# A vision block's attention with the scores placed between the rows of the next projection

## The chip, the cores and the metric

The kernel runs on all 8 cores of one Trainium2 chip. Each core takes 2 of 16 images and works alone; there is no exchange between cores. The metric is the time of one launch on the device in microseconds, that of the slowest core. In each core five engines run their own queues of instructions in order: TensorE (matmuls), VectorE (DVE in the profile), ScalarE (ACT), GpSimd (POOL) and SyncE (SP, which issues DMAs). An instruction that must wait holds up all that is queued behind it on its engine.

## The reference, cut to what matters

```python
def token_mixer(...):                  # a diagonal state-space kernel: h (16, 192, 512)
    ...
def attention(x, weight_qkv, weight_proj):   # 4 groups of 4 query heads, one k and one v each, D = 128
    qkv = einsum('bsh,ph->bsp', x, weight_qkv)
    scores = einsum('bsgqd,btgd->bgqst', q, k) / sqrt(128)   # causal
    out = einsum('bgqst,btgd->bsgqd', softmax(scores), v)
    return einsum('bse,he->bsh', out, weight_proj)
def experts(x, router_weight, router_bias, expert_bias):
    scores = softmax(x @ router_weight.T + router_bias)
    w, idx = top_k(scores, 8)
    return x * sum(w) + sum_k w_k * expert_bias[idx_k]
h = token_mixer(...)
h = h + attention(layernorm(h), ...)
return h + experts(layernorm(h), ...)
```

## The kernel before, in words

A core holds 2 sequences of 192 tokens, cut into three tiles of 128: tiles 0 and 1 are the first 128 tokens of each sequence, tile 2 holds the last 64 of both ("the remainder"). After the token mixer the kernel transposes the normalised tiles (tasks XX), projects them, and goes through four groups g of heads. All products of float32 data are made of float16 halves: a high part that ScalarE writes from PSUM (`high_part`) and a low part that VectorE writes behind it (`low_part`), and three matmuls for each product.

The order of the work is written out by hand in `tasks()`, a list of PSUM tiles that pass through a ring of five banks. Every task takes the bank of the task five places ahead of it in the list, and must wait until that one is free: for scores (S) that is when VectorE has made masks and maxima, for all others when their low part is written. The tasks are XX (transposed tiles), A0 and R0 (group 0's five rows of q and k for tiles 0 and 1, and for the remainder), V (values for all groups), and for each group S (scores: for each sequence one tile for the first 128 queries and one for the remainder), A (the five rows of the next group's q and k, 12 matmuls each), T (transposed probabilities, four tiles) and D (attention, four tiles).

In group g TensorE made all four score tiles, then the five rows of the next group, then output tiles of the group before (`output_group`, 12 matmuls each, for each of three token tiles), the transposes, the last output tile and the attention. ScalarE made the exponentials of both sequences, one right behind the other (six instructions each), and then the high parts of the rows. VectorE made masks and maxima of both sequences, the reciprocals of the sums, then the low parts. GpSimd multiplies the probabilities by the reciprocals (`normalise`, three products for each sequence), and the transposes wait for it.

Weights have to be split as well. The q, k, v weights come in numbered pieces (`W_PIECES`), the output weights in eight pieces of two heads (`WP_PIECES`). Their scale needs a bound: squares of the eight output pieces are summed on ScalarE and VectorE, `norm(2)` on VectorE adds them up, `bound(2)` is a matmul with ones on TensorE, and `scale(2)` on VectorE makes the power of two. Tables of the form `SPLIT_AFTER` and `ACT_SQUARES_AFTER` name the task behind which such a step stands.

At the end, for each token tile: the second layernorm's statistics, router logits, top 8 (`route`, `pick`), transposed expert weights (`turn_weights`), the product with the expert biases (`experts`), and the sum (`finish`), which is stored. `keep_busy` makes matmuls whose result nobody reads.

## Time and profile before

| | |
|---|---|
| median of the 2 runs shown | 200.18 us (192.1 to 208.25) |
| the profiled execution | 189.68 us |
| its span, slowest core (core 4) | 187.8 us |
| spans of the eight cores | 183.4 to 187.8 us |
| TensorE busy on core 4 | 160.6 us, 86% |
| VectorE, ScalarE, GpSimd busy | 137.7, 115.4, 53.2 us |
| chain that ended last | TensorE 57%, VectorE 27%, ScalarE 6% |

The span runs from the first to the last instruction of a core; what lies between it and the time of the execution is the launch. Busy shares are averages over stages with different limits; what a stage waits for is read from the instructions in order of time. The granted clock is TensorE's: 1.00 is 2.4 GHz, 0.50 is 1.2 GHz, and a number between them is a stretch with some of each.

### The profile page before, as it was taken

What the parts mean: (1) busy time and instruction counts of PE and PEld (TensorE: products, weight loads), DVE (VectorE), ACT (ScalarE), POOL (GpSimd) and SP (SyncE); (2) the same over time, 40 slices, a digit from 0 to 9 for tenths busy, and PEclk for the clock granted to TensorE, in tenths of its full rate; (3) what the DMA queues carried; (4) which work ended last, traced back from release to release, by engine and by line L of the source; (5) the groups of instructions that cost most, each with busy time, mean ns of one, the idle gap of its engine ahead of it and who ended that gap; (6) DMA issues with size and microseconds to landing.
All of it is one profiled execution on the core that took longest, in us unless ns stands there. A gap on an engine that the chain in (4) does not pass through costs nothing.

```text
span 187.8 us, 3642 instructions; the slowest of 8 cores (183.4 to 187.8 us)
## 1 busy us (share of the span) xinstructions
PE 160.6 (86%) x1359; PEld 104.1 (55%) x1359; DVE 137.7 (73%) x389; ACT 115.4 (61%) x260; POOL 53.2 (28%) x66
## 2 busy tenths in 40 slices
PE   0069579968599978999699999999999999999892
PEld 0016357758588477655276646476564745447550
DVE  2999999999897887895999573475925781746553
ACT  3089868898833394969759933399714694603240
POOL 2710589999400100490000900004300017011100
PEclk9999955599999999999859999999999999999855
DMA  5999980335133996000000000000000000000004
GB/s 87 323 325 318 325 268 4 59 61 110 35 65 48 323 284 265 0 0 0 3 0 0 0 3 0 0 2 5 0 0 0 3 0 0 0 0 0 3 28 139
DMA packets 9569, 14.50 MB, mean 77 GB/s; under 512 B 6928, under 2 KB 7440, under 8 KB 8528
## 3 DMA queue, kind: packets, MB, share of 16 engines
q1 hardware_dynamic: 9296, 14.01, 25.4%
q10 hardware_dynamic: 256, 0.26, 0.6%
q8 instruction: 11, 0.18, 0.4%
q14 instruction: 6, 0.05, 0.1%
HBM read 12.70 MB, written 1.57 MB: 76 GB/s over the span
## 4 chain that ended last, share of the span: by engine, by line
PE 57%; DVE 27%; ACT 6%; issue 5%; POOL 1%; DMA 1%; DVEq 0%; ACTq 0%
PE four L538 21%; PE four L601 12%; PE four L521 8%; ACT P L862 3%; PE four L594 3%; PE four L593 3%; DVE phase L995 3%; DVE w_arena L1058 2%; PE four L589 2%; DVE four L1006 2%; DVE cp_re L983 2%; DVE cp_re L1009 2%; PE four L701 2%; PE four L688 2%; DVE cosine L996 2%
## 5 line engine op out<-in xcount | busy, mean ns | idle before, releaser
L538 PE MATMUL four<-xT,w_arena 128*128 128x384 f16 (+2 forms) x300 | 40.1, 294 | 1.0 <-ACT xT L804 0.8
L538 PEld LDWEIGHTS four<-xT,w_arena 128*128 128x128 f16 x300 | 26.8, 98 | 13.2 <-issue 1.0
L601 PE MATMUL four<-wp_arena,oT 128*128 128x512 f16 x144 | 32.4, 379 | 0.0
L934 POOL TENSOR_TENSOR P<-P,rec 128x512 f32<-128x512 f32 x8 | 9.2, 1151 | 75.9 <-DVE rec L1102 75.9
L862 ACT ACTIVATE P<-P,nmx,alpha 128x128 f32<-128x128 f32 (+1 forms) x48 | 23.8, 497 | 3.1 <-DVE nmx L1098 2.9
L601 PEld LDWEIGHTS four<-wp_arena,oT 128*128 128x128 f16 x144 | 14.0, 98 | 15.5
L1073 DVE SCALAR_TENSOR_TENSOR PT<-four,PT 128x512 f16<-128x512 f32 (+1 forms) x16 | 9.0, 617 | 12.6 <-ACT PT L804 12.6
L460 PE MATMUL four<-cosine,cp_re 64*64 64x64 f32 x192 | 15.0, 263 | 2.6 <-ACT S L762 2.0
L1058 DVE SCALAR_TENSOR_TENSOR w_arena<-w_arena,w_scale 128x1024 f16<-128x1024 f32 (+2 forms) x11 | 16.1, 1472 | 1.3 <-ACT w_arena L774 1.1
L460 PEld LDWEIGHTS four<-cosine,cp_re 64*64 64x64 f32 x192 | 13.3, 164 | 4.5 <-ACT S L762 2.1
L804 ACT ACTIVATE oT<-four 128x512 f16<-128x512 f32 (+1 forms) x16 | 7.8, 494 | 12.2 <-PE four L594 7.1
L804 ACT ACTIVATE PT<-four 128x512 f16<-128x512 f32 (+1 forms) x16 | 7.5, 547 | 12.5 <-PE four L566 12.5
L462 PE MATMUL four<-phase,cp_im 64*64 64x64 f32 x192 | 14.8, 257 | 0.0
L1073 DVE SCALAR_TENSOR_TENSOR oT<-four,oT 128x512 f16<-128x512 f32 (+1 forms) x16 | 8.5, 554 | 7.4 <-ACT oT L804 7.3
L774 ACT ACTIVATE w_arena<-w_arena,w_scale 128x1024 f16<-128x1024 f32 (+2 forms) x11 | 13.2, 1226 | 0.9 <-ACT S L762 0.9
L462 PEld LDWEIGHTS four<-phase,cp_im 64*64 64x64 f32 x192 | 13.4, 172 | 0.0
L921 POOL TENSOR_TENSOR cp_u<-xc,phase 128x512 f32<-128x512 f32 x6 | 9.9, 1653 | 10.8 <-DVE phase L995 10.3
L1094 DVE CUSTOM_DVE_ANT_0 P<-four,cst 128x128 f32<-128x128 f32 (+1 forms) x48 | 11.9, 309 | 1.4 <-PE four L521 1.3
L521 PE MATMUL four<-kT,qT 128*128 128x128 f16 (+1 forms) x144 | 11.7, 249 | 0.7 <-DVE kT L1073 0.7
L928 POOL TENSOR_TENSOR rstd<-rstd,cst 128x1 f32<-128x1 f32 x6 | 3.5, 591 | 29.1 <-DVE rstd L1079 29.1
L804 ACT ACTIVATE qT<-four 128x256 f16<-128x256 f32 (+1 forms) x32 | 8.5, 321 | 5.2 <-PE four L538 5.2
L521 PEld LDWEIGHTS four<-kT,qT 128*128 128x128 f16 x144 | 10.8, 109 | 1.4 <-DVE kT L1073 0.9
(172 smaller groups left out, 315.6 us busy)
## 6 DMA issues: line engine op xcount, KB each, us to landing
wp_arena<-in_wp SPq DMA_DIRECT2D x4, 1024.0 KB, 11.2
w_arena<-in_wq SPq DMA_DIRECT2D x3, 1280.0 KB, 21.3
w_arena<-in_wq SPq DMA_DIRECT2D x1, 2304.0 KB, 13.8
ssm_out<-S SPq DMA_DIRECT2D x10, 64.0 KB, 1.8
H<-ssm_out SPq DMA_DIRECT2D x4, 128.0 KB, 3.0
out<-z SPq DMA_DIRECT2D x2, 256.0 KB, 2.1
tab<-in_phase_constants SPq DMA_DIRECT2D x1, 384.0 KB, 6.5
par<-in_par SPq DMA_DIRECT2D x1, 336.0 KB, 4.4
```

Source lines behind the costliest of these rows:

```text
L460: pe.matmul(o, pair_at(cp_re[rows, n % CP_SLOTS], s).rearrange("p q r -> p (q r)"), pair_at(cosine[rows, sub(n), A_LEN:], s), start=True, ...
L462: mm = pe.matmul(o, pair_at(cp_im[rows, n % CP_SLOTS], s).rearrange("p q r -> p (q r)"), pair_at(phase[rows, sub(n), A_LEN:], s), start=Fa ...
L521: mm = pe.matmul(b, lhs_of(i, l), rhs_of(i, r), start=(i == 0 and c == 0), stop=(last and i == n - 1 and c == 2))
L538: mm = pe.matmul(b[:, 0:cols.stop - cols.start], w_parts[:, row, l, k, :], xT[:, r, k, cols], start=(l + r + k == 0), stop=(r == 1 and k = ...
L601: mm = pe.matmul(acc[j][:, :], oT[:, l, h, j * P:(j + 1) * P], wp[:, g * QPG + h, r, :], start=(g == 0 and h == 0 and c == 0), stop=(g == ...
L774: act.activation(w_parts[:, r0:r1, 0], w_f32[:, r0:r1], ACT.Copy, scale=w_scale[:, 0:1] if r0 < ROWS0 else w_scale[:, 1:2]).then_inc(w_hi, 1)
L804: ins = act.activation(out_, in_of(of(task)), ACT.Copy, scale=scale)
L862: e = act.activation(t, t, ACT.Exp, bias=nmx[:, b2, i:i + 1], scale=alpha[:, min(g, 1):min(g, 1) + 1], accum_out=sums[:, b2, i:i + 1])
L921: pool.tensor_tensor(cp_of(cp_u), x_of(0, n, xc), a_of(phase, n), ALU.mult)
L1058: dve.scalar_tensor_tensor(out=w_parts[:, r0:r1, 1], in0=w_f32[:, r0:r1], scalar=w_scale[:, 0:1] if r0 < ROWS0 else w_scale[:, 1:2], in1=w ...
L1073: ins = dve.scalar_tensor_tensor(out=to, in0=in_of(of(task)), scalar=s, in1=leading, op0=ALU.mult, op1=ALU.subtract)
L1094: ins = dve.tensor_tensor_reduce(o, s, m, 1.0, -3e38, ALU.add, ALU.max, mx[:, b2, c:c + 1])
```

## The change

The scores go between the rows of the next projection: first scores of sequence 0, row 0, its second scores, row 1, first scores of sequence 1, row 2, its second scores, rows 3 and 4. Since rows of the next group are now written while scores of this group are still read, q and k get two buffers (`qTs[:, g % 2]`, `kTs[:, g % 2]`). ScalarE and VectorE follow the same order. One output tile of the group before stands between the rows and the first transposes (two in the last group), one between the first and the second transposes, one between the attention tiles. In group 0 `bound(2)` and the values of tile 2 stand behind the first transposes. Some squares, splits, `norm(2)` and `scale(2)` get other places. XX of tile 2 comes ahead of the second V, and its statistics earlier on VectorE. At the end, tile 0 is finished by ScalarE and GpSimd instead of VectorE and stored under a semaphore of its own, its weights are transposed ahead of tile 2, and one `keep_busy` matmul goes.

```diff
-    out += [("V", 0), ("V", 1), ("XX", 2)] + [("R0", j) for j in range(QPG + 1)]
+    out += [("V", 0), ("XX", 2), ("V", 1)] + [("R0", j) for j in range(QPG + 1)]
...
-        SPLIT_AFTER = {("V", 0): ("rows", 5), ("XX", 2): ("rows", 6), ("T", 0, 3): ("rows", 7), ("V", 2): ("rows", 8),
-                       ("A", 2, 1): ("rows", 9), ("A", 2, 2): ("rows", 10), ("A", 3, 1): ("output", 4), ("A", 3, 2): ("output", 5)}
+        SPLIT_AFTER = {("V", 0): ("rows", 5), ("V", 1): ("rows", 6), ("V", 2): ("rows", 7), ("T", 0, 3): ("rows", 8),
+                       ("T", 1, 3): ("rows", 9), ("D", 1, 1): ("rows", 10), ("T", 2, 3): ("output", 4), ("D", 2, 1): ("output", 5)}
...
             values(0)
+            xx(2)
             values(1)
-            xx(2)
...
             for g in range(NKV):
-                ready(("R0", QPG) if g == 0 else ("A", g, QPG))
-                scores(g)
+                first_scores(g, 0)
                 if g < NKV - 1:
                     pe.wait_ge(w_split, row_end(g + 1))
...
+                next_row(g, 0)
+                rest_scores(g, 0)
+                next_row(g, 1)
+                first_scores(g, 1)
+                next_row(g, 2)
+                rest_scores(g, 1)
+                next_row(g, 3)
+                next_row(g, QPG)
+                if g == 0:
+                    turn_first(g, 0)
+                    bound(2)
+                    values(2)
+                    turn_first(g, 1)
+                    turn_rest(g)
+                    for t in range(2 * BATCH):
+                        attend(g, t)
+                    continue
                 if g == 1:
                     pe.wait_ge(router_centred, 1)
...
+                ready(("D", g - 1, TT))
+                output_group(g - 1, 0)
+                if g == NKV - 1:
+                    output_group(g - 1, 1)
+                turn_first(g, 0)
+                output_group(g - 1, 1 if g < NKV - 1 else 2)
+                turn_first(g, 1)
+                turn_rest(g)
+                attend(g, 0)
+                attend(g, 1)
+                if g < NKV - 1:
+                    output_group(g - 1, 2)
+                attend(g, 2)
+                attend(g, 3)
...
             for g in range(NKV):
+                if g < NKV - 1:
+                    high_parts([("A", g + 1, 0)])
+                exponentials(g, 0)
+                if g < NKV - 1:
+                    high_parts([("A", g + 1, 1), ("A", g + 1, 2)])
+                exponentials(g, 1)
...
-                    if task == ("T", 0, 3):
+                    if task == ("A", 1, QPG):
                         norm(2)
-                    if task == ("D", 0, 1):
+                    if task == ("V", 2):
                         scale(2)
...
             for g in range(NKV):
-                mask_max(g, 0)
-                mask_max(g, 1)
+                mask_max(g, 0, 0)
+                low_next(g, 0)
+                mask_max(g, 0, 1)
+                negate_max(g, 0)
+                if g == 0:
+                    for n in DVE_SQUARES_AFTER_MAX[0]:
+                        square_output_weights(n)
+                low_next(g, 1)
+                mask_max(g, 1, 0)
+                if g < NKV - 1:
+                    reciprocals(g, 0)
+                low_next(g, 2)
+                mask_max(g, 1, 1)
+                negate_max(g, 1)
...
                 for n in SPLIT_BEFORE.get(g, ()):
                     low_output_weights(n)
...
-            for j in range(TT):
+            for j in range(BATCH):
                 root(1, f_var, f_rstd, j)
+            pool.wait_ge(picked, 1)
+            pool.wait_ge(inverted, 1)
+            own(pool.tensor_tensor(small[:, 5, 0:1], small[:, 4, 0:1], small[:, 3, 0:1], ALU.mult))
+            own(pool.tensor_tensor(small[:, 5, 0:1], small[:, 5, 0:1], rstd[:, 1, 1, 0:1], ALU.mult))
+            pool.tensor_scalar(small[:, 6, 0:1], small[:, 5, 0:1], 1.0, None, ALU.add, ALU.bypass)
+            own(pool.tensor_scalar(small[:, 7, 0:1], mv[:, 1, 0, 0:1], small[:, 5, 0:1], -1.0, ALU.mult, ALU.mult))
+            root(1, f_var, f_rstd, TT - 1)
+            own(pool.tensor_scalar(h2[:, 0, :], h2[:, 0, :], small[:, 6, 0:1], small[:, 7, 0:1], ALU.mult, ALU.add))
+            pool.wait_ge(scaled, 1)
+            pool.tensor_tensor(z[:, 0, :], z[:, 0, :], h2[:, 0, :], ALU.add).then_inc(first_made, 1)
```

TensorE in group 0 before, from the scores to the bound. The names are the tensors written and read: `kT,qT` scores, `xT,w_arena` rows, `cst,P` transposes of probabilities, `w_arena,xT` values, `PT,V` attention, `nrm,cst` the bound; `x60` are 60 instructions in a row.

```order
L521 MATMUL four<-kT,qT 128x128 x12
L521 MATMUL four<-kT,qT 128x192 x6
L521 MATMUL four<-kT,qT 128x128 x12
L521 MATMUL four<-kT,qT 128x192 x6
L538 MATMUL four<-xT,w_arena 128x384 x60
L566 MATMUL four<-cst,P 128x128 x8
L571 MATMUL four<-cst,P 128x128 x4
L575 MATMUL four<-cst,P 128x128 x2
L521 MATMUL four<-w_arena,xT 128x512 x12
L589 MATMUL four<-PT,V 128x512 x6
L500 MATMUL four<-nrm,cst 128x1
```

And now:

```order
L528 MATMUL four<-kT,qT 128x128 x12
L545 MATMUL four<-xT,w_arena 128x384 x12
L528 MATMUL four<-kT,qT 128x192 x6
L545 MATMUL four<-xT,w_arena 128x384 x12
L528 MATMUL four<-kT,qT 128x128 x12
L545 MATMUL four<-xT,w_arena 128x384 x12
L528 MATMUL four<-kT,qT 128x192 x6
L545 MATMUL four<-xT,w_arena 128x384 x24
L579 MATMUL four<-cst,P 128x128 x4
L507 MATMUL four<-nrm,cst 128x1
L528 MATMUL four<-w_arena,xT 128x512 x12
L579 MATMUL four<-cst,P 128x128 x4
```

The 60 matmuls of five rows are cut into four pieces between the scores, and the bound, which stood behind the first two attention tiles, now stands behind the first transposes, ahead of the values.

VectorE in group 0 before, from the last square to the low part of V (`qT`, `kT` low parts of rows, `PT` of transposes, `oT,wp_squares` a square, `nrm` is `norm(2)`):

```order
L1052 SCALAR_TENSOR_TENSOR oT,wp_squares<-wp_arena 128x1024
L1073 SCALAR_TENSOR_TENSOR qT<-four,qT 128x2x128
L1073 SCALAR_TENSOR_TENSOR qT<-four,qT 128x2x64
L1073 SCALAR_TENSOR_TENSOR kT<-four,kT 128x2x128
L1073 SCALAR_TENSOR_TENSOR kT<-four,kT 128x2x64
L1073 SCALAR_TENSOR_TENSOR PT<-four,PT 128x4x128 x2
L1073 SCALAR_TENSOR_TENSOR PT<-four,PT 128x8x64
L1073 SCALAR_TENSOR_TENSOR PT<-four,PT 128x256
L1023 TENSOR_REDUCE nrm<-wp_squares 128x1
L1024 TENSOR_SCALAR nrm<-nrm 128x1
L1058 SCALAR_TENSOR_TENSOR w_arena<-w_arena,w_scale 128x2x512
L1073 SCALAR_TENSOR_TENSOR V<-four,V 128x512
```

And now, from the second negation to the low part of V:

```order
L1154 TENSOR_SCALAR nmx<-mx,minus_alpha 128x6
L1107 SCALAR_TENSOR_TENSOR oT,wp_squares<-wp_arena 128x1024 x2
L1158 RECIPROCAL rec<-sums 128x6
L1128 SCALAR_TENSOR_TENSOR qT<-four,qT 128x2x128
L1128 SCALAR_TENSOR_TENSOR qT<-four,qT 128x2x64
L1107 SCALAR_TENSOR_TENSOR oT,wp_squares<-wp_arena 128x1024
L1128 SCALAR_TENSOR_TENSOR kT<-four,kT 128x2x128
L1128 SCALAR_TENSOR_TENSOR kT<-four,kT 128x2x64
L1078 TENSOR_REDUCE nrm<-wp_squares 128x1
L1079 TENSOR_SCALAR nrm<-nrm 128x1
L1128 SCALAR_TENSOR_TENSOR PT<-four,PT 128x4x128
L1128 SCALAR_TENSOR_TENSOR V<-four,V 128x512
```

`norm(2)` moved ahead of all low parts of transposes; the squares and the rest of the rows stand in front of it behind the second negation and reciprocal.

ScalarE in group 1 before, from the pieces of output weights (`wp_arena`) over the exponentials (`P,sums`) to the first row's high part:

```order
L798 ACTIVATE wp_arena<-wp_arena,w_scale 128x2x512 x2
L862 ACTIVATE P,sums<-P,nmx,alpha 128x128 x4
L862 ACTIVATE P,sums<-P,nmx,alpha 128x192 x2
L862 ACTIVATE P,sums<-P,nmx,alpha 128x128 x4
L862 ACTIVATE P,sums<-P,nmx,alpha 128x192 x2
L804 ACTIVATE qT<-four 128x2x128
L804 ACTIVATE qT<-four 128x2x64
```

And now:

```order
L830 ACTIVATE wp_arena<-wp_arena,w_scale 128x2x512 x2
L836 ACTIVATE qT<-four 128x2x128
L836 ACTIVATE qT<-four 128x2x64
L893 ACTIVATE P,sums<-P,nmx,alpha 128x128 x4
L893 ACTIVATE P,sums<-P,nmx,alpha 128x192 x2
L836 ACTIVATE qT<-four 128x2x128
L836 ACTIVATE qT<-four 128x2x64
L836 ACTIVATE qT<-four 128x2x128
L836 ACTIVATE qT<-four 128x2x64
L893 ACTIVATE P,sums<-P,nmx,alpha 128x128 x4
L893 ACTIVATE P,sums<-P,nmx,alpha 128x192 x2
```

One row's high part stands ahead of the exponentials of the first sequence and two between those of the two sequences.

## Rows read from the trace of the kernel before

**Rows 1.** Spans and mean granted clock of the cores
```profile
core 4: 187.8 us, clock 0.918
...
core 7: 183.4 us, clock 0.980
```

**Rows 2.** Core 4 by stretch: busy PE, PEld, DVE, ACT, POOL; clock; DMA
```profile
92.00:100.00 8.00, 8.00 (x51) 5.41 (x51) 7.32 (x35) 4.54 (x10) 0.00 (x0) 0.57 0.01 2
100.00:125.00 25.00, 25.00 (x165) 14.78 (x163) 15.47 (x44) 15.52 (x43) 4.96 (x6) 1.00 0.00 1
```

**Rows 3.** TensorE of core 4, groups 1 to 3: start, us, instruction [idle before]
```profile
122.27 2.50 PE L521 MATMUL four<-kT,qT 128*128 128x128 f16 x36
124.61 9.91 PE L538 MATMUL four<-xT,w_arena 128*128 128x384 f16 x60
134.36 5.34 PE L601 MATMUL four<-wp_arena,oT 128*128 128x512 f16 x24
...
147.51 2.50 PE L521 MATMUL four<-kT,qT 128*128 128x128 f16 x36
```

**Rows 4.** TensorE of core 4 in time, group 0 and, last, group 3
```profile
66.97 3.82 PE L538 MATMUL four<-xT,w_arena 128*128 128x128 f16 x60 [0.83 <-ACT xT L804]
71.48 2.50 PE L521 MATMUL four<-kT,qT 128*128 128x128 f16 x36 [0.70 <-DVE kT L1073]
...
85.56 2.75 PE L521 MATMUL four<-w_arena,xT 128*128 128x512 f16 x12
...
91.66 0.27 PE L593 MATMUL four<-PT,V 128*128 128x256 f16 x1 [1.49 <-DVE V L1073]
...
95.34 4.19 PE L521 MATMUL four<-kT,qT 128*128 128x128 f16 x36
...
158.56 0.66 PE L566 MATMUL four<-cst,P 128*128 128x128 f32 x4 [0.34 <-POOL P L937]
```

**Rows 5.** TensorE of core 7 in time, group 1
```profile
96.44 9.91 PE L538 MATMUL four<-xT,w_arena 128*128 128x384 f16 x60
```

**Rows 6.** ScalarE of core 4 in time, group 0
```profile
74.16 0.49 ACT L862 ACTIVATE P<-P,nmx,alpha 128x128 f32<-128x128 f32 x1 [2.02 <-DVE nmx L1098]
...
77.14 0.48 ACT L862 ACTIVATE P<-P,nmx,alpha 128x128 f32<-128x128 f32 x1
...
80.12 1.38 ACT L804 ACTIVATE qT<-four 128x256 f16<-128x256 f32 x6
...
84.21 1.06 ACT L790 ACTIVATE PT<-wp_arena 128x1024 f32<-128x1024 f32 x1
```

**Rows 7.** VectorE of core 4 in time, groups 0, 1 and 3
```profile
72.37 0.29 DVE L1094 CUSTOM_DVE_ANT_0 P<-four,cst 128x128 f32<-128x128 f32 x1 [0.94 <-PE four L521]
...
74.03 0.28 DVE L1094 CUSTOM_DVE_ANT_0 P<-four,cst 128x128 f32<-128x128 f32 x1
...
75.69 1.22 DVE L1052 SCALAR_TENSOR_TENSOR oT<-wp_arena 128x1024 f32<-128x1024 f32 x1
...
78.67 1.94 DVE L1052 SCALAR_TENSOR_TENSOR oT<-wp_arena 128x1024 f32<-128x1024 f32 x1
...
80.76 1.64 DVE L1073 SCALAR_TENSOR_TENSOR qT<-four,qT 128x256 f16<-128x256 f32 x6
...
94.51 0.15 DVE L1030 TENSOR_SCALAR inv<-four 128x1 int32<-128x1 int32 x1
...
100.74 2.48 DVE L1065 SCALAR_TENSOR_TENSOR wp_arena<-wp_arena,w_scale 128x1024 f16<-128x1024 f32 x2
...
154.10 0.18 DVE L1102 RECIPROCAL rec<-sums 128x6 f32<-128x6 f32 x1
```

**Rows 8.** TensorE of core 4 in time, expert biases at the end
```profile
175.63 1.13 PE L701 MATMUL four<-eb,wT 64*128 64x256 f32 x4 [0.73 <-ACT wT L880]
```

**Rows 9.** GpSimd of core 4 in time, normalising in groups 0 and 1
```profile
79.49 1.59 POOL L936 TENSOR_TENSOR P<-P,rec 128x256 f32<-128x256 f32 x1
...
104.39 0.61 POOL L936 TENSOR_TENSOR P<-P,rec 128x256 f32<-128x256 f32 x1
```

More of the change, by code:

```diff
@@ L430, in _ @@
                 sp.dma_start(wp_f32[:, QPG * c:QPG * (c + 1)], wp_d[:, QPG * c:QPG * (c + 1)]).then_inc(wp_in[c], 16)
-            for j in range(BATCH):
-                sp.wait_ge(out_made, j + 1)
-                sp.dma_start(out[j, 0:S0], z[:, j, :]).then_inc(out_stored, 16)
+            sp.wait_ge(first_made, 1)
+            sp.dma_start(out[0, 0:S0], z[:, 0, :]).then_inc(out_stored, 16)
+            sp.wait_ge(out_made, 1)
+            sp.dma_start(out[1, 0:S0], z[:, 1, :]).then_inc(out_stored, 16)
             store_last(sp, 0)
@@ L561, in turn_probs, with first_scores @@
-            def turn_probs(g):
-                for b2 in range(2):
-                    pe.wait_ge(probs, 2 * g + b2 + 1)
-                    b = take(("T", g, b2))
-                    for h in range(QPG):
-                        mm = pe.transpose(b[:, h * P:(h + 1) * P], P0[:, b2, h, :], ident)
-                    mm.then_inc(full, 1)
+            def first_scores(g, b2):
+                qT, kT = qTs[:, g % 2], kTs[:, g % 2]
+                if b2 == 0:
+                    ready(("A0", QPG) if g == 0 else ("A", g, QPG))
+                b = take(("S", g, b2, 0))
+                for h in range(QPG):
+                    mm = split_product(b[:, h * S0:(h + 1) * S0], 1, lambda t, l: qT[:, l, b2, h * S0:(h + 1) * S0],
+                                       lambda t, r: kT[:, r, b2, 0:S0])
+                mm.then_inc(full, 1)
@@ new lines, in rest_scores @@
+            def rest_scores(g, b2):
+                qT, kT = qTs[:, g % 2], kTs[:, g % 2]
+                if g == 0 and b2 == 0:
+                    ready(("R0", QPG))
+                b = take(("S", g, b2, 1))
+                for r2 in range(2):
+                    at = QPG * S0 + r2 * P
+                    mm = split_product(b[:, r2 * SEQ:(r2 + 1) * SEQ], 1, lambda t, l: qT[:, l, b2, at:at + P],
+                                       lambda t, r: kT[:, r, b2, :])
+                mm.then_inc(full, 1)
@@ L568, in turn_probs, with turn_first, turn_rest @@
+            def turn_first(g, b2):
+                pe.wait_ge(probs, 2 * g + b2 + 1)
+                b = take(("T", g, b2))
+                for h in range(QPG):
+                    mm = pe.transpose(b[:, h * P:(h + 1) * P], P0[:, b2, h, :], ident)
+                mm.then_inc(full, 1)
+            def turn_rest(g):
                 b = take(("T", g, 2))
@@ L666, in _ @@
-                turn_probs(g)
-                if g == 0:
-                    values(2)
-                else:
-                    for j in range(early, TT):
-                        output_group(g - 1, j)
-                for t in range(2 * BATCH):
-                    attend(g, t)
-                    if g == 0 and t == 1:
-                        bound(2)
+                ready(("D", g - 1, TT))
+                output_group(g - 1, 0)
+                if g == NKV - 1:
+                    output_group(g - 1, 1)
@@ L1306, in _ @@
             pick(0)
+            dve.reciprocal(small[:, 3, 0:1], small[:, 1, 0:1]).then_inc(inverted, 1)
             add_tile(2)
```

134 lines of the change are left out of this document (65 added, 69 removed).

## The prediction

> **What bounds the kernel now.** I read the spans of all cores first, then the slowest core stage by stage, then TensorE, ScalarE and VectorE in order of time. Core 4 is the slowest with a span of 187.8 us, core 7 the fastest with 183.4 us [rows 1]; the execution took 189.68 us, 1.88 us more than the span. From about 99.5 us TensorE is gapless through groups 1 and 2: in 100 to 125 us it is busy for all 25.00 us at full clock while VectorE has 15.47 and ScalarE 15.52 [rows 2]. There only TensorE's own work counts, and a group lasts 25.24 us (scores at 122.27, the next at 147.51) [rows 3]. Nothing can be won there by finer interleaving; a new wait of TensorE can only be added.
>
> Waits of TensorE are found in group 0 and at the end. In group 0 the scores start at 71.48 us [rows 4]. V of tile 2 starts at 85.56, and the third attention tile only at 91.66, after 1.49 us for VectorE's low part of V [rows 4]. On core 4 the granted clock is then 0.57 in 92 to 100 us [rows 2]: the scores of group 1, from 95.34, take 4.19 us against 2.50 at full clock [rows 3, 4]. Core 7 made the same waits and kept its clock; its rows of group 1 begin at 96.44 [rows 5], core 4's at 95.34 + 4.19 = 99.5.
>
> **Start of group 0.** The change centres tile 2 earlier, lets its transposition run between two V tiles, and lets the first scores start without the remainder of k. Before, the remainder rows waited 0.83 us for the turned tile 2 (xT) and the scores 0.70 us for k [rows 4]. The turned tile is now there some 0.3 us after TensorE asks, and the scores need a free bank at about 70.25 and no k remainder: 0.83 + 0.70 - 0.3 = 1.2 us before 71.48. All five rows and the scores take 9.75 + 2.34 us as before (124.61 to 134.36 and 122.27 to 124.61) [rows 3], so TensorE is through with them at 82.4, and with the first transposes of probabilities at 82.9 if the probabilities are there: GpSimd then has them since 82.0 to 82.9.
>
> **The new wait in group 0.** In the new order of TensorE, bound(2), a matmul on VectorE's norm(2), stands between the first transposes and V of tile 2. I follow the queues that lead to norm(2). Prices: a projected row 9.75/5 = 1.95 on TensorE; its high part 1.38/3 = 0.46 on ScalarE [rows 6]; its low part 1.64/3 = 0.55 on VectorE [rows 7]; the six exponentials of a sequence 2.98 (74.16 to 77.14) [rows 6]; a square 1.06 and its read on ScalarE, 1.22 on VectorE, so 1.2 on both [rows 6, 7]; the masks of one sequence 1.65 with the negation (72.37 to 74.03), four of them 0.85 [rows 7].
> Row 0 is full at 72.9. High part until 73.55, low part until 74.1; then the second masks and the negation, 74.95. Exponentials of sequence 0 until 78.0. Only behind them stands row 1 on ScalarE (78.4), then square 4 (79.6) and row 2 (80.05). VectorE meanwhile: row 1 low 79.0, first masks of sequence 1 79.85, reciprocal, row 2 low 80.6, second masks and negation 81.4. Exponentials of sequence 1 until 84.45; rows 3 and 4 high until 85.35; square 6 until 86.55. VectorE: row 3 low 85.5, square 7 86.7, row 4 low 87.25, norm(2) 87.55. TensorE, done at 82.9, therefore waits some 4.65 us before it may start V of tile 2, which it began at 85.56 before [rows 4]. Queued behind it are V, the other transposes and all attention tiles, and behind V's low part on VectorE now stand scale(2), output_factor and the centred router weights (1.55 us, eight instructions that begin at 94.51) [rows 7] ahead of the low parts of the transposes.
> At full clock V runs 87.65 to 90.25 and the transposes end at 91.35. ScalarE: V 91.0, weight piece 7 92.0, transposes 92.5 to 93.3. VectorE: V 91.65, scale and router 93.2, piece 7 94.4, low parts of the transposes 95.0 to 95.95. The second attention tile finishes on the first of these and the third on the last; the four end at 97.85. The scores of group 1 then start there and not at 95.34: +2.5 us. If they run at full clock, core 4 gets back 4.19 - 2.34 = 1.85 of it. Together **+0.65**.
>
> **The clock.** Before, an idle stretch of about 2.2 us was followed by the low clock on core 4 [rows 2] and likewise on six others, and not on core 7 [rows 5]. The new idle stretch is twice as long, so I take V (2.59 us of work) to run at 1.2 instead of 2.4 GHz: **+2.6**, with 0 as the other end, since core 7 kept its clock.
> The Trainium skill ("TensorE: Matmul & The Clock Gate", What's actually happening) says that the throttled state is the default and activity releases it. By that rule alone V starts slow everywhere and the sum stays as it is here; by core 7's row an idle stretch need not cost anything, and the sum would be 2.6 us lower.
>
> **Groups 1 and 2.** The first output tile of the group before stands behind all five rows, as it did, and needs two split pieces of output weights. On VectorE they stand behind the negation of sequence 1, as before, but this negation now hangs on two turns between ScalarE and VectorE. From the scores' start: row 0 full 2.65, high 3.3, low 3.85, masks and negation 4.65, exponentials 7.7, row 1 high 8.15, low 8.7, first masks 9.55, reciprocal 9.7, row 2 low 10.25, masks and negation 11.0, the two pieces 2.48 [rows 7]: 13.4. TensorE is there at 2.34 + 9.75 = 12.1 [rows 3]. New wait 1.3 us, once in group 1 and once in group 2: **+2.6**. The lower end is 0, if 1.3 us of hand-overs are shorter than I took them; the upper end comes below under contention.
>
> **Group 3.** Only one of three output tiles now follows the first transposes, where before all three ran ahead of both. The reciprocal of sequence 0 came at 154.10 [rows 7], GpSimd's three products follow for some 2.4 us, to 156.5; two tiles, 5.18 us, from 147.51 + 2.34 end at 155.0 [rows 3]. The wait of 1.5 us replaces the 0.34 us that the second transposes waited [rows 4], and the rest shifts by about **+0.95**.
>
> **Tail.** Tile 0's expert weights are turned before tile 2, so that experts(0) loses its wait of 0.73 us [rows 8] and logits(2) come 0.9 us earlier; the one dummy matmul ahead of experts(1), 0.4 us, goes; tile 0's scaling and sum leave ScalarE's and VectorE's last chain. I take **-1.2**, between -0.4 (the dummy alone) and -1.6. GpSimd's root for tile 2 now stands behind four products of one column; even at the 0.61 us of a whole product [rows 9] they and the root take 3.1 us, less than the logits of tile 2 still need, and the first store moves off SP's end. The second copies of q and k cost no instruction.
>
> **Sum.** +0.65 + 2.6 + 2.6 + 0.95 - 1.2 = +5.6 us; 189.68 + 5.6 = 195.3 us. The median shown, 200.18, lies between two runs of 192.1 and 208.25; the profiled execution is faster than both, and I forecast one that is comparable to it.
>
> **Rivals.**
> 1. The waits come, the clock stays (core 7's behaviour). Without the 2.6 us: 192.7. For it speaks core 7, against it seven cores. Chance 0.22.
> 2. Contention and a second loss of clock. GpSimd's second product took 1.59 us beside VectorE's squares and 0.61 alone [rows 9], the square 1.94 instead of 1.22 [rows 7]. In groups 1 and 2 the first sequence's products would now lie beside the weight pieces: 0.7 us more in each, 0.7 for square 7 ahead of norm(2), and the 2.1 us in which the second attention tile waits could bring slow scores again, 1.85. Up to +4: 199.3, with half of it 197.3. The Trainium skill ("GPSIMD Engine Reference", Key points) states the contention with VectorE instructions of two SBUF inputs, which the weight pieces are; the rows show it for the squares, and no row has it for the pieces, since GpSimd rested beside them. Chance 0.20.
> 3. Not slower: norm(2) comes before TensorE asks. Its place is bound(2), its price 1 us per us. If ScalarE's exponentials follow each other without rows and squares between, norm(2) is done by 82.9, nothing waits, the clock stays: group 1 starts at 93.2, and the sum is -2.15 - 1.85 + 2.6 + 0.95 - 1.2 = -1.65: 188.0. The change breaks even when norm(2) comes some 3 us earlier than my 87.55 and V keeps its clock. Against it: the new order of ScalarE puts two rows and square 4 between the two sequences. Chance 0.10.
>
> **How the numbers follow.** The forecast has 0.48. Two per cent, about what a measurement of this kernel can tell from no change, is 3.8 us: the bounds are 185.9 and 193.5. Slower by more: most of the forecast (0.44), rival 2 (0.20) and a little of rival 1: 0.66. Faster by more: half of rival 3, 0.05. Within: 0.29. The range reaches from 190.5 (rival 1 with all but 0.4 us of the waits of groups 1 and 2 gone) to 198.7 (rival 2 without its last tenths).
>
> **What would show it.** TensorE idle for 4 to 5 us ahead of V of tile 2, ended by norm(2); V's 12 matmuls at over 4 us; in groups 1 and 2 about 1.3 us ahead of the first output tile, ended by a weight piece; in group 3 1.5 us ahead of the first transposes, ended by GpSimd; the first scores near 70.3; and a tail from the last output tile that is 1.2 us shorter. I am wrong if norm(2) ends before 84 us, or if groups 1 and 2 stay at 25.2 us.

## The result and the profile after

The change makes the kernel slower: the ratio of its time to the kernel before is **1.069**, 95% interval 1.062 to 1.076. Its median is 203.31 us in 11 runs, against 192.16 us in ten runs of the kernel before beside it. Forecast were 195.3 us (1.030 of the profiled execution's 189.68), with a range that ended at 198.7: the direction was right, the size much too small. The profiled execution of the changed kernel took 201.79 us, so 12.1 us more than that of before, and all its cores lie within 1.3 us. Ratios compare only runs in which no die was disturbed, so they are not the quotients of the medians, which take all runs, and where a kernel below has no ratio, too few runs were undisturbed and its spans and rows are read instead.

Spans of the changed kernel (to rows 1):

```profile
core 0: 198.8 us, clock 0.919
...
core 7: 199.9 us, clock 0.929
```

TensorE of the changed kernel's slowest core, 7, in order of time (start, busy us, line, operation, count, and in brackets the idle time ahead and what ended it); to rows 3, 4, 5 and 8:

```profile
70.80 0.83 PE L528 MATMUL four<-kT,qT 128*128 128x128 f16 x12 [0.60 <-DVE qT L1128]
...
84.00 0.66 PE L579 MATMUL four<-cst,P 128*128 128x128 f32 x4 [0.96 <-POOL P L982]
89.15 0.59 PE L507 MATMUL four<-nrm,cst 128*128 128x1 f32 x2 [4.49 <-DVE nrm L1079]
89.59 4.48 PE L528 MATMUL four<-w_arena,xT 128*128 128x512 f16 x12
...
96.38 0.59 PE L604 MATMUL four<-PT,V 128*128 128x512 f16 x2 [0.56 <-ACT PT L836]
98.82 0.39 PE L604 MATMUL four<-PT,V 128*128 128x512 f16 x1 [1.86 <-DVE PT L1128]
...
102.49 1.46 PE L528 MATMUL four<-kT,qT 128*128 128x128 f16 x12
103.75 3.61 PE L545 MATMUL four<-xT,w_arena 128*128 128x384 f16 x12
...
119.02 2.75 PE L616 MATMUL four<-wp_arena,oT 128*128 128x512 f16 x12 [2.21 <-DVE wp_arena L1120]
...
132.17 0.84 PE L528 MATMUL four<-kT,qT 128*128 128x128 f16 x12
132.85 2.11 PE L545 MATMUL four<-xT,w_arena 128*128 128x384 f16 x12
...
146.63 4.23 PE L616 MATMUL four<-wp_arena,oT 128*128 128x512 f16 x12 [2.21 <-DVE wp_arena L1120]
...
161.46 2.50 PE L528 MATMUL four<-kT,qT 128*128 128x128 f16 x36
...
170.34 0.66 PE L579 MATMUL four<-cst,P 128*128 128x128 f32 x4 [1.19 <-POOL P L982]
...
178.37 5.35 PE L616 MATMUL four<-wp_arena,oT 128*128 128x512 f16 x24
```

The waits that were forecast are all there: norm(2) ahead of V of tile 2, the second attention tile, a weight piece once in group 1 and once in group 2, GpSimd in group 3. What one row alone does not say is how slow the instructions behind them are. V's twelve matmuls take 4.48 instead of 2.75 us [rows 4]. Behind the second attention wait the first scores of group 1 take 1.46 us, where those of group 2 take 0.84, and row 0 takes 3.61, where a row is 2.11. Behind one of the two weight waits the output tile takes 4.23, not 2.75. The granted clock of these stretches (to rows 2):

```profile
89.00:95.00 6.00, 5.85 (x24) 3.18 (x25) 0.95 (x3) 0.89 (x2) 0.00 (x0) 0.66 0.00 0
100.00:105.00 5.00, 5.00 (x24) 2.59 (x24) 4.31 (x13) 2.79 (x4) 0.00 (x0) 0.50 0.01 3
...
124.00:132.00 8.00, 8.00 (x44) 4.16 (x42) 5.84 (x8) 5.22 (x8) 0.00 (x0) 1.00 0.00 0
...
146.60:150.70 4.10, 4.07 (x13) 1.66 (x14) 1.34 (x5) 1.25 (x6) 1.97 (x3) 0.64 0.00 0
```

From 100 to 105 us TensorE is busy all the time and gets the lower of its two levels throughout (0.50, that is 1.2 GHz). Behind the weight wait of group 2 it gets 0.64, part of the stretch at either level. Three losses of clock, then, where the sum held one. All eight cores have the first two; the third comes in group 1 on cores 0, 1, 2, 4, 5 and 6, in group 2 on cores 3 and 7.

VectorE of the same core in groups 0 and 2 and GpSimd in group 2, to rows 7 and 9:

```profile
86.68 1.49 DVE L1107 SCALAR_TENSOR_TENSOR oT<-wp_arena 128x1024 f32<-128x1024 f32 x1
...
140.60 0.62 DVE L1128 SCALAR_TENSOR_TENSOR qT<-four,qT 128x256 f16<-128x256 f32 x2 [3.58 <-ACT qT L836]
...
143.25 0.63 DVE L1154 TENSOR_SCALAR nmx<-mx,minus_alpha 128x6 f32<-128x6 f32 x1
143.79 2.69 DVE L1120 SCALAR_TENSOR_TENSOR wp_arena<-wp_arena,w_scale 128x1024 f16<-128x1024 f32 x2
```

```profile
142.24 1.04 POOL L979 TENSOR_TENSOR P<-P,rec 128x512 f32<-128x512 f32 x1 [20.59 <-DVE rec L1158]
143.24 0.61 POOL L981 TENSOR_TENSOR P<-P,rec 128x256 f32<-128x256 f32 x1
```

The two weight pieces release TensorE at 146.63, 14.5 us after the scores of the group; the forecast had 13.4. GpSimd's products run beside the negation and the pieces. The negation starts 0.01 us behind the second product and ends with it (143.88 against 143.85).

Start of the last output tiles before, on cores 4 and 0, for the tail:

```profile
163.56 5.35 PE L601 MATMUL four<-wp_arena,oT 128*128 128x512 f16 x24
```

```profile
161.81 5.35 PE L601 MATMUL four<-wp_arena,oT 128*128 128x512 f16 x24
```

Core 0 ended at 184.6 us, so its tail was 22.79 us; core 4's, with a clock loss of its own, 187.8 - 163.56 = 24.24 [rows 1]. After, it is 199.9 - 178.37 = 21.53 us.

| stretch, core 7 after against core 4 before | forecast | measured | the miss |
|---|---|---|---|
| up to the scores of group 1 (95.34 to 102.49) | +5.11 | +7.15 | 0.87 clock in the attention tiles; 1.94 V begins later than worked out; -0.87 V loses less clock (1.73 for 2.6); 0.10 the rest |
| group 1 (26.93 to 29.68) | -0.55 | +2.75 | 2.08 clock (0.59 scores, 1.49 row 0); 0.91 longer weight wait; 0.31 the rest, of which 0.16 is core 4's gain: it was put at 1.85, and by the starts of scores and rows before (95.34 and 99.37, against 2.34) it is 1.69 |
| group 2 (25.24 to 29.29) | +1.30 | +4.05 | 1.68 clock; 0.91 longer weight wait; 0.16 the rest |
| group 3 (16.05 to 16.91) | +0.95 | +0.86 | none |
| tail (24.24 to 21.53) | -1.20 | -2.71 | 1.45 of it core 4's own loss before; 1.26 against core 0 |
| sum | +5.6 | +12.1 | |

### The profile page after: what moved, and what is told of

Same layout as the page of the kernel before. It is cut to its first block, busy times and chain, and to the rows that moved or that the text cites. A ratio compares the mean times of both kernels' runs of the same rounds, so it can differ in the third digit from the quotient of the medians.

```text
span 199.9 us, 3650 instructions; the slowest of 8 cores (198.6 to 199.9 us)
## 1 busy us (share of the span) xinstructions
PE 159.5 (80%) x1358; PEld 101.7 (51%) x1358; DVE 137.8 (69%) x389; ACT 115.5 (58%) x260; POOL 54.3 (27%) x72
## 4 chain that ended last, share of the span: by engine, by line
PE 42%; DVE 38%; ACT 9%; issue 6%; DMA 1%; POOL 1%; DVEq 1%
PE four L616 14%; PE four L545 7%; PE four L528 6%; ACT P L893 6%; DVE P L1148 4%; DVE wp_arena L1120 4%; DVE qT L1128 3%; DVE w_arena L1113 3%; PE four L609 3%; PE four L608 3%; DVE phase L1050 3%; PE four L604 2%; DVE four L1061 2%; DVE cp_re L1038 2%; DVE cp_re L1064 2%
## 5 line engine op out<-in xcount | busy, mean ns | idle before, releaser
L545 PE MATMUL four<-xT,w_arena 128*128 128x384 f16 (+2 forms) x300 | 43.1, 300 | 0.3 <-DVE xT L1128 0.3
L616 PE MATMUL four<-wp_arena,oT 128*128 128x512 f16 x144 | 34.4, 391 | 4.4 <-DVE wp_arena L1120 4.4
L979 POOL TENSOR_TENSOR P<-P,rec 128x512 f32<-128x512 f32 x8 | 8.3, 1040 | 92.7 <-DVE rec L1158 92.7
L1128 DVE SCALAR_TENSOR_TENSOR qT<-four,qT 128x256 f16<-128x256 f32 (+1 forms) x32 | 9.8, 347 | 17.0 <-ACT qT L836 17.0
L467 PE MATMUL four<-cosine,cp_re 64*64 64x64 f32 x192 | 14.0, 245 | 4.5 <-POOL cp_im L969 4.5
L467 PEld LDWEIGHTS four<-cosine,cp_re 64*64 64x64 f32 x192 | 12.5, 151 | 6.3 <-issue 3.3
L806 ACT ACTIVATE w_arena<-w_arena,w_scale 128x1024 f16<-128x1024 f32 (+2 forms) x11 | 13.2, 1225 | 1.0 <-ACT S L794 1.0
L469 PE MATMUL four<-phase,cp_im 64*64 64x64 f32 x192 | 13.7, 239 | 0.0
L528 PE MATMUL four<-kT,qT 128*128 128x128 f16 (+1 forms) x144 | 12.1, 236 | 0.6 <-DVE qT L1128 0.6
L469 PEld LDWEIGHTS four<-phase,cp_im 64*64 64x64 f32 x192 | 12.6, 155 | 0.0
L528 PEld LDWEIGHTS four<-kT,qT 128*128 128x128 f16 x144 | 10.3, 102 | 2.4 <-DVE qT L1128 0.7
L1120 DVE SCALAR_TENSOR_TENSOR wp_arena<-wp_arena,w_scale 128x1024 f16<-128x1024 f32 x8 | 10.4, 1332 | 0.3 <-ACT wp_arena L830 0.3
```

Of the source, the lines that this page charges most:

```text
L467: pe.matmul(o, pair_at(cp_re[rows, n % CP_SLOTS], s).rearrange("p q r -> p (q r)"), pair_at(cosine[rows, sub(n), A_LEN:], s), start=True, ...
L469: mm = pe.matmul(o, pair_at(cp_im[rows, n % CP_SLOTS], s).rearrange("p q r -> p (q r)"), pair_at(phase[rows, sub(n), A_LEN:], s), start=Fa ...
L528: mm = pe.matmul(b, lhs_of(i, l), rhs_of(i, r), start=(i == 0 and c == 0), stop=(last and i == n - 1 and c == 2))
L545: mm = pe.matmul(b[:, 0:cols.stop - cols.start], w_parts[:, row, l, k, :], xT[:, r, k, cols], start=(l + r + k == 0), stop=(r == 1 and k = ...
L616: mm = pe.matmul(acc[j][:, :], oT[:, l, h, j * P:(j + 1) * P], wp[:, g * QPG + h, r, :], start=(g == 0 and h == 0 and c == 0), stop=(g == ...
L806: act.activation(w_parts[:, r0:r1, 0], w_f32[:, r0:r1], ACT.Copy, scale=w_scale[:, 0:1] if r0 < ROWS0 else w_scale[:, 1:2]).then_inc(w_hi, 1)
```

## The experiments

Ratios are against the kernel before, in runs on the same chip. Experiments 1 to 4, 5 to 8 and 9 to 11 each shared a chip, and 12 ran on another.

**1. bound(2) back at its place.** In TensorE's and VectorE's order:

```diff
-                    bound(2)
                     values(2)
 ...
                         attend(g, t)
+                        if t == 1:
+                            bound(2)
 ...
-                    if task == ("A", 1, QPG):
+                    if task == ("T", 0, 3):
                         norm(2)
-                    if task == ("V", 2):
+                    if task == ("D", 0, 1):
                         scale(2)
```

> The changed kernel with bound(2), norm(2) and scale(2) back at the places they had before. Theory (three waits of TensorE, each with a loss of clock behind it): the 4.49 us ahead of V of tile 2 go and V runs in about 2.75 us; the second transposes then wait some 1 us for GpSimd, since the exponentials of sequence 1 end at 85.7. Group 1 starts at 96 to 97 us and not at 102.5; ratio to the kernel before about 1.037. Rival (the wait is only passed on, to the probabilities of sequence 1 or to the attention tiles): group 1 starts at 100 or later, ratio 1.055 or more.

Measured: 196.72 us, ratio 1.029 [1.017, 1.041]. TensorE of its slowest core, 6:

```profile
84.28 2.75 PE L528 MATMUL four<-w_arena,xT 128*128 128x512 f16 x12
88.84 0.66 PE L579 MATMUL four<-cst,P 128*128 128x128 f32 x4 [1.81 <-POOL P L983]
...
95.72 1.46 PE L528 MATMUL four<-kT,qT 128*128 128x128 f16 x12
...
111.73 4.44 PE L616 MATMUL four<-wp_arena,oT 128*128 128x512 f16 x12 [2.21 <-DVE wp_arena L1121]
```

V starts 5.3 us earlier at full clock, 1.81 us come back as a wait for the probabilities of sequence 1, and group 1 starts at 95.72 instead of 102.49. The scores behind those waits are still slow on seven of the eight cores: the clock loss at group 1 did not need bound(2). Core 2 kept the clock there, and its first output tiles were slow in both groups (4.32 and 4.01 us).

**2 and 11. The weight pieces early**, run twice:

```diff
                 negate_max(g, 0)
+                if 0 < g < NKV - 1:
+                    for n in SPLIT_BEFORE[g]:
+                        low_output_weights(n)
 ...
-                for n in SPLIT_BEFORE.get(g, ()):
-                    low_output_weights(n)
                 if g == NKV - 1:
+                    for n in SPLIT_BEFORE[g]:
+                        low_output_weights(n)
```

> The changed kernel with VectorE's low parts of the two pieces of output weights in groups 1 and 2 right behind the negation of sequence 0, where VectorE stood idle for 3.6 us. Theory: the 2.21 us ahead of the first output tile go in both groups, and the tile behind them at half clock (4.06 to 4.44 instead of 2.75 us, in one of the two groups) goes too: groups of about 26.3 us, ratio about 1.037. Rival (the two turns between ScalarE and VectorE hold TensorE elsewhere, at the transposes of probabilities): the groups stay at 28.5 us or more, ratio 1.06 or more.

> The changed kernel with the weight pieces of groups 1 and 2 behind the negation of sequence 0, once more for its time. Theory as for the first run of it: both waits of 2.21 us and the slow output tile behind one of them go, 6 us of the 12.5: ratio about 1.037. Rival: 1.06.

Measured: first 199.18 us, without a ratio; then 198.76 us, ratio 1.051 [1.040, 1.062], between the numbers of theory and rival. The rows settle it. TensorE of the first run's core 0:

```profile
128.66 0.84 PE L528 MATMUL four<-kT,qT 128*128 128x128 f16 x12
...
140.75 2.75 PE L616 MATMUL four<-wp_arena,oT 128*128 128x512 f16 x12
...
153.90 2.50 PE L528 MATMUL four<-kT,qT 128*128 128x128 f16 x36
```

Group 2 lasts 25.24 us, to the hundredth what it lasted before [rows 3]; no wait and no slow tile are left. So six cores of the second run end at 192.5 to 193.0 us, some 6 us earlier than in the changed kernel, as the theory has it. The one run of the first in which no core was late took 194.74 us. The other two cores of the second end at 196.5 and 196.8; its cores 0 and 1, the spans and the stretch of the first projections:

```profile
core 0: 196.8 us, clock 0.928
core 1: 192.5 us, clock 0.943
...
53.00:63.00 10.00, 10.00 (x67) 8.39 (x67) 6.11 (x14) 2.14 (x5) 0.00 (x0) 0.69 0.46 123
53.00:63.00 10.00, 10.00 (x81) 7.84 (x81) 8.09 (x21) 2.35 (x7) 0.55 (x1) 1.00 0.65 177
```

Core 0 begins the first scores of group 0 at 73.70 us and core 1 at 69.94. TensorE is busy all the time on both from 53 to 63 us, but core 0 is granted 0.69 and core 1 1.00: the lateness is a loss of clock too, ahead of the work that the change reorders. It lifts the slowest core, and the time with it.

**3. Matmuls of no use in the waits**, so that TensorE has work and the data come no earlier:

```diff
+            def hold_clock(to, n):
+                for _ in range(n):
+                    pe.matmul(to[:, 0:PT], xT[:, 0, 0, 0:P], xT[:, 0, 0, :], start=True, stop=True)
 ...
+                    hold_clock(acc[1], 27)
                     bound(2)
```

and likewise 8 ahead of the second attention tile, 13 ahead of output tile 0 of groups 0 and 1.

> The changed kernel with matmuls of no use in TensorE's waits: 27 ahead of bound(2), 8 ahead of the second attention tile, 13 ahead of the first output tile of groups 0 and 1, each 384 columns, 0.16 us at full clock. All waits of the data stay. Theory (half of the loss is clock): V of tile 2 takes 2.75 instead of 4.48 us, scores and first row of group 1 lose their extra 2.1 us, the output tile behind the weight pieces takes 2.75 us; 5 to 6 us less in all, ratio about 1.04. Rival (the clock stands beside the path, the waits alone set the time, or the clock falls for another reason than the idle stretch): ratio 1.06 or more.

Measured: 197.92 us, ratio 1.040 [1.032, 1.048], 5.6 us less at 192 us. TensorE of core 7:

```profile
84.39 4.55 PE L577 MATMUL four<-xT 128*128 128x384 f16 x27
...
89.28 2.75 PE L528 MATMUL four<-w_arena,xT 128*128 128x512 f16 x12
...
99.57 0.84 PE L528 MATMUL four<-kT,qT 128*128 128x128 f16 x12
100.25 2.11 PE L545 MATMUL four<-xT,w_arena 128*128 128x384 f16 x12
```

V could start no earlier (89.28 against 89.59) and still group 1 starts 2.9 us earlier. At least two fifths of the whole loss, which is 13.2 us by the ratios, is clock. Cores 1, 2, 3 and 7 keep it throughout; on the other four the scores of group 1 are slow once more, though the eight matmuls left 1.27 to 1.28 us of the second attention wait on all of them.

**4. Both moves together** (1 and 2).

> Both moves together, bound(2) back and the weight pieces early, in the changed kernel. Theory (nothing but these waits and the clock behind them makes the change slow): both gains add, 12 us or so less than the changed kernel, ratio 1.00 to 1.01; what is left is group 3 with about +0.9 and the second attention wait, against the start and the tail with about -1 each. Rival (the interleaved order itself costs): ratio 1.03 or more.

Measured: 192.27 us, ratio 0.998 [0.991, 1.005]. These two waits and the clock behind them are the loss. The scores of group 1 are still slow on six cores, as they were before on seven. On the other two, cores 1 and 2, groups 1 and 2 last 25.24 us each: gapless again and no shorter than before, so the finer interleaving brings nothing there. Beside the start and the tail, which experiment 5 puts at 1.0%, under one per cent remains, in the probabilities' waits of group 0 and in group 3 (experiment 10).

**5. Start and tail alone**: in the kernel before, the change's lines for tile 2 and all those for the tail; scores, rows and output tiles keep the old order.

```diff
-            values(1)
             xx(2)
+            values(1)
 ...
-                ready(("R0", QPG) if g == 0 else ("A", g, QPG))
+                ready(("A0", QPG) if g == 0 else ("A", g, QPG))
```

> The kernel before with the two small parts of the change alone: the earlier start of group 0 (tile 2 centred earlier, turned between two V tiles, first scores without the remainder of k) and the new tail. Scores, rows and output tiles keep the old order. Theory (both terms stand as forecast): first scores 1.2 us earlier, tail 1.2 us shorter, some 2.3 us of about 188: ratio 0.988. Rival (the earlier start is lost at the waits of group 0 behind it): tail alone, ratio 0.994.

Measured: 196.21 against 198.16 us, ratio 0.990 [0.982, 0.998]. The interval holds the rival's 0.994 as well, so the rows decide. The tail is there: 189.9 - 168.28 = 21.62 us on core 0, against 22.79 before. The earlier start is there with 0.7 of its 1.2 us: in the changed kernel the waits ahead of the first scores are 0.25 and 0.60 us on every core, against 0.83 and 0.70 before [rows 4]. Together that is 1.9 us, 1.0%. On the chip of experiments 5 to 8 the kernel before is slower too, and in the dense stretch of this kernel the cores are granted 0.81 to 0.88. In 110 to 118 us, core 0:

```profile
110.00:118.00 8.00, 8.00 (x39) 4.42 (x38) 3.48 (x8) 1.92 (x4) 0.00 (x0) 0.81 0.01 2
```

The Trainium skill ("TensorE: Matmul & The Clock Gate", Seeing it yourself) states a peak-current limiter that takes a die to 13/16 of the clock, 0.81, when three or more of its cores run dense matmuls. The rows agree on this chip. The trace of before does not: there the same work ran at 1.00 on all eight cores (core 4: [rows 2]).

**6. Pieces 7 and 8 of the split rows behind the attention tiles**, on top of 5:

```diff
-("T", 0, 3): ("rows", 7), ("V", 2): ("rows", 8),
+("D", 0, 1): ("rows", 7), ("D", 0, 3): ("rows", 8),
```

> The same as the start and tail alone, and pieces 7 and 8 of the split rows moved behind the attention tiles of group 0, so that VectorE's low part of V of tile 2 follows norm(2) at once. Theory (the 1.49 us wait ahead of the third attention tile is the 1.27 us piece ahead of V's low part, and the clock falls behind that wait): the wait is about 0.3 us, the scores of group 1 take 2.5 and not 4.1 to 4.2 us: 1.2 plus about 1.7 us, ratio about 0.972. Rival A (the clock falls behind a shorter wait as well): ratio 0.981. Rival B (another chain ends the wait at the same time): ratio 0.988.

Measured: 192.44 against 198.16 us, ratio **0.971** [0.964, 0.978], the number of the theory, but not by its steps alone. TensorE of core 0:

```profile
90.83 0.27 PE L597 MATMUL four<-PT,V 128*128 128x256 f16 x1 [0.26 <-DVE V L1092]
...
93.39 2.50 PE L523 MATMUL four<-kT,qT 128*128 128x128 f16 x36
97.32 7.00 PE L540 MATMUL four<-xT,w_arena 128*128 128x384 f16 x42 [1.43 <-DVE w_arena L1077]
```

The wait of 1.49 us [rows 4] is 0.26 and the scores run at full clock, on all cores but 5 (3.98 us behind the same wait). But the rows of group 1 need piece 8, and wait 1.43 us for it. So on core 0 the stretch from the first scores to these rows is only 1.2 us shorter than in 5 (26.77 against 27.95). Part of the 3.8 us between the two times is luck with late cores: in 5 the slowest core ended 1.6 us or more behind the median core in every run, here in three of six by 1.5 us or less.

**7. GpSimd's products later**: in the changed kernel, the reciprocal of sequence 0 behind the two weight pieces.

```diff
                 mask_max(g, 1, 0)
-                if g < NKV - 1:
+                if g == 0:
                     reciprocals(g, 0)
 ...
-                if g == NKV - 1:
+                if g > 0:
                     reciprocals(g, 0)
                 reciprocals(g, 1)
```

> The changed kernel with the reciprocal of sequence 0 in groups 1 and 2 behind the two weight pieces, so that GpSimd's three products do not run beside the negation and the pieces on VectorE. Theory (of the 0.9 us by which the new wait in groups 1 and 2 is longer than forecast, some 0.6 is VectorE beside GpSimd): negation 0.23 instead of 0.63 us, both pieces 2.48 instead of 2.69, TensorE's wait ahead of the first output tile about 1.5 instead of 2.21 us. Rival (the hand-overs between ScalarE and VectorE are longer than forecast, GpSimd does not matter): 2.1 us or more.

Measured once: 203.65 us, on the slower chip. VectorE of core 7, and TensorE of core 0:

```profile
147.08 0.23 DVE L1154 TENSOR_SCALAR nmx<-mx,minus_alpha 128x6 f32<-128x6 f32 x1
147.22 2.47 DVE L1120 SCALAR_TENSOR_TENSOR wp_arena<-wp_arena,w_scale 128x1024 f16<-128x1024 f32 x2
```

```profile
122.22 2.75 PE L616 MATMUL four<-wp_arena,oT 128*128 128x512 f16 x12 [1.50 <-DVE wp_arena L1120]
```

The wait falls from 2.21 us, which experiment 8 shows on the same chip, to 1.50, as expected. Of the 0.7 us, 0.6 is VectorE beside GpSimd (0.40 for the negation, 0.22 for the pieces) and 0.1 the reciprocal itself, which no longer stands ahead of them. Behind these waits of 1.50 to 1.52 us the output tile took 2.75 us on cores 0 to 3 in both groups; on the other four, behind 0.77 to 1.51 us, nowhere over 3.31.

**8. Matmuls of no use ahead of bound(2) alone.**

> The changed kernel with 27 matmuls of no use of 384 columns ahead of bound(2) and at no other place. Theory (each loss of clock belongs to the wait ahead of it): V of tile 2 runs in 2.75 us, but behind the second attention wait of about 1.9 us the scores of group 1 still take 1.46 instead of 0.83 us and the first row 2.8 to 3.6 instead of 2.11 on most cores, and the first output tile is slow in group 1 or 2. Rival (the losses are one: the clock that fell at bound(2) goes on falling later): no later loss on any core.

Measured once: 203.92 us. TensorE of core 0:

```profile
89.84 2.75 PE L528 MATMUL four<-w_arena,xT 128*128 128x512 f16 x12
...
97.33 0.39 PE L608 MATMUL four<-PT,V 128*128 128x512 f16 x1 [1.85 <-DVE PT L1133]
...
101.35 1.46 PE L528 MATMUL four<-kT,qT 128*128 128x128 f16 x12
102.61 3.09 PE L545 MATMUL four<-xT,w_arena 128*128 128x384 f16 x12
...
117.36 4.44 PE L620 MATMUL four<-wp_arena,oT 128*128 128x512 f16 x12 [2.21 <-DVE wp_arena L1125]
```

V keeps its clock on all eight cores, and both later losses stay: the scores of group 1 are slow on all eight, its output tile takes 4.44 to 4.62 us on seven. Each follows a wait of its own; holding the clock once did not help the next stretch.

**9 and 12. Two versions that go on from 6.** 9 has pieces 7 and 8 at other places (the first lines below), 12 has besides `scale(2)` and what follows it later (the last lines):

```diff
-("D", 0, 1): ("rows", 7), ("D", 0, 3): ("rows", 8),
+("V", 2): ("rows", 7), ("D", 0, 0): ("rows", 8),
 ...
-                    if task == ("D", 0, 1):
+                    if task == ("D", 0, 3):
                         scale(2)
```

> The kernel before with the start and the tail of the change, and pieces 7 and 8 of the split rows moved by one place each (7 behind V of tile 2, 8 behind the first attention tile) instead of both behind the attention tiles. Theory: V's low part follows norm(2), the 1.49 us wait is under 0.4 us and no loss of clock follows it, as with both pieces late; and the 1.43 us that the late piece 8 cost ahead of the rows of group 1 is gone: ratio 0.963. Rival (VectorE has as much to do up to the scores of group 1 in any order, so that masks or piece 8 end the next wait): ratio 0.970 or more.

> As the run before with pieces 7 and 8 one place later each, and scale(2), output_factor and the centred router weights (eight instructions of VectorE, 1.6 us) behind the last attention tile of group 0 instead of behind the second. Theory (VectorE's backlog at the turn from group 0 to group 1 ends the waits of 0.21 and 1.03 us inside the scores of group 1, or is hidden where these run at half clock): the two waits go or fall under 0.4 us, ratio 0.970, group 1's rows start 24.5 us after the first scores of group 0 and not 25.5. Rival (ScalarE's weight pieces, which need scale(2), come later and hold the exponentials or the output tile of group 1): a wait ahead of the first output tile, ratio 0.98 or more.

Measured: 9 gives 187.11 us, ratio 0.981 [0.947, 1.014], which settles nothing; two of its cores start late, as in 11. In its rows 0.21 and 1.03 us return on six cores as waits of the scores for VectorE, which has as much to do in any order, as the rival had it; what ends them are low parts of attention tiles. The other two cores run the scores at the lower clock instead (4.20 us on core 0). 12 gives 185.54 against 191.56 us, ratio **0.977** [0.970, 0.984], which holds the number of its theory and that of its rival. TensorE of core 0:

```profile
91.87 1.34 PE L523 MATMUL four<-kT,qT 128*128 128x128 f16 x18
93.42 1.34 PE L523 MATMUL four<-kT,qT 128*128 128x128 f16 x18 [0.21 <-DVE oT L1092]
94.60 9.91 PE L540 MATMUL four<-xT,w_arena 128*128 128x384 f16 x60
```

The 1.03 us are gone, the rows start 24.27 us after the first scores of group 0 (70.33), and no wait ahead of the output tile has taken their place, so the rival is out. 6 and 12 are the two versions that beat the kernel before by 2 to 3%; both take the start and the tail of the change and leave its interleaving out. On core 3 of 12 the scores still take 4.00 us, after waits of 0.23 and 0.26 us.

**10. Group 3 in the old order**, on top of 4:

```diff
                     output_group(g - 1, 1)
+                    output_group(g - 1, 2)
                 turn_first(g, 0)
-                output_group(g - 1, 1 if g < NKV - 1 else 2)
+                if g < NKV - 1:
+                    output_group(g - 1, 1)
```

> The changed kernel with bound(2) back and the weight pieces early, and in group 3 the three output tiles ahead of both transposes of probabilities, as before. Theory (the term of group 3 is real): the 1.20 us ahead of the first transposes become 0.2 to 0.4 us, 0.9 us less than without this edit, ratio about 0.993 where both moves alone gave 0.998. Rival (the wait moves to the attention tiles of group 3): 0.998.

Measured: 192.0 us against 192.21, without a ratio. The wait ahead of the first transposes is gone, the second transposes wait 0.38 us, as before [rows 4], and group 3 up to the last output tiles takes 163.72 - 147.64 = 16.08 us on core 0, against 16.91. The term of group 3 is real and was sized rightly; the time of the whole run cannot show 0.8 us.

## Why the prediction was right and wrong

- **Start, -1.2: right in kind, too large.** 0.68 us of the waits ahead of the first scores went; 0.60 us for a low part of q stayed. The first scores begin at 69.97 to 70.80 us, before at 70.85 to 71.65.
- **The new wait in group 0: right, its size in part by luck.** Its place and its end (norm(2)) are those worked out, and 4.49 us are near 4.65. But both of its ends came 1.6 us late. TensorE waited 0.96 us for the probabilities ahead of it, which the sum had taken to be there. norm(2) ended at 89.09 and not 87.55: 0.55 is core 7's own later start, 0.4 the second negation (0.63 for 0.23 us) and 0.3 the last square (1.49 for 1.22), both beside GpSimd's products, the rest hand-overs. The sum held no contention there; the second rival put it at 0.7.
- **The clock at V: right**, at +1.7 on core 7 (4.48 against 2.75 us) less than +2.6; over the cores V took 4.05 to 5.28 us.
- **The clock behind the second attention wait: failed.** The sum took the scores of group 1 to "run at full clock" and gave core 4 1.85 us back. This wait of 1.86 us, which the text had found, was followed by a second loss, 0.87 + 2.08 = 2.95 us. The kernel before had such a loss at these scores on seven cores; the sum took it as gone, with no row that said so. It stood only in the second rival, at 1.85 us. Experiment 8 shows that it is a loss of its own, experiment 3 that it goes on four cores when part of the wait is filled.
- **Groups 1 and 2, +1.3 each: wrong in size.** The wait was 2.21 us twice. 0.6 of the 0.9 us is the negation and the pieces beside GpSimd (experiment 7), which the text had put into a rival instead of the sum, though the queue that it followed puts the products beside the pieces. The rest are hand-overs. And a third loss of clock, 1.68 us in one of the two groups on core 7, was in neither the sum nor a rival. So even the second rival, the nearest, ended at 199.3.
- **Group 3, +0.95, and the tail, -1.2: right**, 0.86 and, against an undisturbed core, -1.26.
- **The base.** Core 4's slow tail before was taken as part of the kernel; 1.45 us of it were not. This hid some of the miss.

The term that failed is the clock, counted once, at the longest wait, and not behind the other new waits; the waits of groups 1 and 2 were mis-sized, 2.21 us for 1.3. With 2.95 + 1.68 for the other two losses and 1.82 for the longer waits of groups 1 and 2 the sum would have been 201.75 us; 1.45 for core 4's tail, and what else the table lists, then cancel by chance.

The Trainium skill ("TensorE: Matmul & The Clock Gate", Why this matters for your kernels) advises against long idle gaps between bursts of matmuls. The trace agrees at the wait of 4.49 us; that shorter ones, of 1.86 and 2.21 us, can cost as much again, experiments 3 and 8 show. Not every one does: of the two waits of 2.21 us one was free on each core, and those of 1.50 to 1.52 us on cores 0 to 3 in experiment 7 were all free.

That the contention of GpSimd with VectorE instructions of two SBUF inputs ("GPSIMD Engine Reference", Key points, in the Trainium skill) covers the weight pieces is seen at 2.69 against 2.47 us; the negation, on six columns only, lost more by it, 0.63 against 0.23.

Open: why the clock falls on some cores and not on others behind equal waits (1.27 us in 3, 2.21 us in groups 1 and 2 of the changed kernel, two of under 0.3 us in 12); and why it falls on single cores in the first projections, where it makes them 3 to 4 us late.

## What to carry to other kernels

Where an instruction order adds waits to a matmul engine, price each wait twice: the idle time, and the work behind it at half clock, which may come behind every wait of some 2 us and not behind the longest alone. Where the kernel before already pays such a loss, do not count it as gone unless its wait goes. A finer interleaving won nothing in stretches that were gapless already; what it moves on the other engines (here a norm and two weight pieces behind a longer chain of exponentials) must be given a new place where those engines stand idle, and then the loss is gone. Take the small parts of a change apart: here two of them brought 1%, and with a mended order of two pieces 2 to 3%.

## What the runs showed of the hardware

An instruction on six columns (the negation) that started just behind a GpSimd product ended with it, after 0.63 us instead of 0.23, while the two 128x1024 pieces grew by 9%, from 2.47 to 2.69 us. Matmuls of no use in a wait of 4.5 us kept the clock at 1.00 for the work behind them on every core (experiments 3 and 8). In the same dense stretch two chips granted 1.00 (before) and 0.81 to 0.88 (experiment 5); in experiment 7, on the second of them, cores 0 and 3 had 1.00 from 135 to 147 us, with TensorE busy throughout. Single cores lost 3 to 4 us in the first projections by a granted clock of 0.69 against 1.00 (experiment 11).
